# Weight pairs for q, k and v made by ScalarE and DVE instead of GpSimd

## What was changed

```diff
+            def weight_hi(kind, g, j):
+                if kind == "q":
+                    act.wait_ge(scale_q, g + 1)
+                    sl = q_cols(g, j)
+                    copy(wq[g % 2][0][:, sl], raw_q[:, sl], group_pair(s_q, g)[:, 0:1]).then_inc(wq_hi, 1)
+                elif kind == "kv":
+                    act.wait_ge(scale_kv, 2 * g + 2)
+                    copy(kv_part(wkv[g % 2][0], g, j), kv_part(raw_kv, g, j), group_pair((s_k, s_v)[j], g)[:, 0:1]
+                         ).then_inc(wkv_hi, 1)
...
                 if n == 20:
                     square_lora()
+                for chunk in weight_chunks(n):
+                    weight_hi(*chunk)
...
+            def weight_low(kind, g, j):
+                if kind == "q":
+                    dve.wait_ge(wq_hi, KC * g + j + 1)
+                    sl = q_cols(g, j)
+                    scaled_low(wq[g % 2][1][:, sl], raw_q[:, sl], group_pair(s_q, g)[:, 0:1], wq[g % 2][0][:, sl]
+                               ).then_inc(wq_done, 1)
...
                     lora_add(lora)
                     norm_stats(2, lora)
+                for chunk in weight_chunks(n):
+                    weight_low(*chunk)
...
-                for chunk in weight_chunks(n):
-                    weight_chunk(*chunk)
+                for kind, g, j in weight_chunks(n):
+                    if kind == "o":
+                        o_chunk(g, j)
```

More of the change, by code:

```diff
@@ L240, in build @@
         ctx_hi, ctx_lo = sem("ctx_hi"), sem("ctx_lo")
-        wq_hi, wq_scaled, wq_done = sem("wq_hi"), sem("wq_scaled"), sem("wq_done")
-        wkv_hi, wkv_scaled, wkv_done = sem("wkv_hi"), sem("wkv_scaled"), sem("wkv_done")
+        wq_hi, wq_done = sem("wq_hi"), sem("wq_done")
+        wkv_hi, wkv_done = sem("wkv_hi"), sem("wkv_done")
         wo_scaled, wo_done = sem("wo_scaled"), sem("wo_done")
@@ L295, in kv_part, with group_pair @@
             return chunks(w[:, 0:KC * L.kvw], KC)[:, :, j * L.hd:(j + 1) * L.hd]
+        def group_pair(s, g):
+            return s[:, 2 * (g % 2):2 * (g % 2) + 2]
         def lora_part(w, j):
@@ L932, in _ @@
             for k in range(KC):
-                q_block_hi(k)
+                weight_hi("q", 0, k)
             for j in range(2):
-                kv_block_hi(j)
+                weight_hi("kv", 0, j)
             context_hi(0)
@@ L1178, in lora_add @@
                                          ALU.mult, ALU.add).then_inc(lora_added, 1)
+            def weight_low(kind, g, j):
[4 more added lines that the diff above has]
+                               ).then_inc(wq_done, 1)
+                elif kind == "kv":
+                    dve.wait_ge(wkv_hi, 2 * g + j + 1)
+                    scaled_low(kv_part(wkv[g % 2][1], g, j), kv_part(raw_kv, g, j), group_pair((s_k, s_v)[j], g)[:, 0:1],
+                               kv_part(wkv[g % 2][0], g, j)).then_inc(wkv_done, 1)
             def step(n):
@@ L1255, in _ @@
             for k in range(KC):
-                q_block_low(k)
+                weight_low("q", 0, k)
             for j in range(2):
-                kv_block_low(j)
+                weight_low("kv", 0, j)
             norm_low(0, 1)
@@ L1425, in scale_pair @@
                 return power(out, mean.to_broadcast([P, 2]), both_half[:, :])
-            def group_pair(s, g):
-                c = 2 * (g % 2)
-                return s[:, c:c + 2]
             def k_eps(g, tiles):
@@ L1474, in split, with o_chunk @@
                 pool.tensor_tensor(lo, raw, hi, ALU.subtract).then_inc(done, 1)
[L1476 to L1494, removed]
+            def o_chunk(g, j):
+                if g >= 2:
+                    pool.wait_ge(y_done, NT * (g - 1))
+                sl = slice(j * D, (j + 1) * D)
+                split(raw_o[:, sl], [w[:, sl] for w in wo[g % 2]], group_pair(s_o, g)[:, 0:1],
+                      wo_scaled, o_blocks(g) + j + 1, wo_done)
             def context_scales(i, tiles):
```

## The program it belongs to

```python
x = x + tanh(g_xattn[0]) * L0_xattn(layernorm(x), ctx, Wq, Wk, Wv, Wo, q_norm_w, k_norm_w)  # 32 heads, 8 kv heads, head_dim 128
x = x + tanh(g_ffn[0])   * L0_ffn(layernorm(x), A, B, Wr, br)     # 8 experts of rank 16, softmax router
x = x + tanh(g_xattn[1]) * L1_xattn(layernorm(x), ctx, Wq, Wk, Wv, Wo)  # 16 heads, 4 kv heads, head_dim 96
x = x + tanh(g_ffn[1])   * L1_ffn(layernorm(x), W_gate, W_up, W_down)   # silu(gate) * up, 1792 wide

def xattn(latents, context, ...):
    kv = concat([context, latents], axis=1)
    q, k, v = latents @ Wq, kv @ Wk, kv @ Wv          # L0 also: rms_norm of q and k
    probs = softmax(q @ k.T * scale)                  # 4 query heads per kv head
    return (probs @ v) @ Wo
```

## Baseline

| | |
|---|---|
| time, median of 3 runs | 1288.46 us (1287.38 to 1291.2) |
| profiled execution: its time, its span | 1286.45 us, 1284.3 us |
| busy TensorE (PE) | 1167.1 us, 91% |
| busy DVE | 856.5 us, 67% |
| busy ScalarE (ACT) | 764.3 us, 60% |
| busy GpSimd (POOL) | 804.0 us, 63% |
| mean granted TensorE clock | 0.965 of full speed |

### Its profile

How to read it: one execution, slowest core, us unless ns; L and a number is a source line. 1 busy time by engine, 2 the same in 40 slices (tenths; PEclk the granted TensorE clock), 3 DMA queues, 4 the chain that set the end, 5 groups by cost and what they waited for, 6 DMA issues and landing times. The chain is left out here.

```text
span 1284.3 us, 22940 instructions
## 1 busy us (share of the span) xinstructions
PE 1167.1 (91%) x7263; PEld 728.5 (57%) x7263; DVE 856.5 (67%) x1973; ACT 764.3 (60%) x2599; POOL 804.0 (63%) x966
## 2 busy tenths in 40 slices
PE   7668899999789999999999987789899997799998
PEld 5435556556456566566566655556576675455554
DVE  5557567676467577667676788887688876753434
ACT  6656667677557677677677654466566764522221
POOL 4788979978978978889889765247376640100000
PEclk8889999999889999999999998999999998899999
DMA  7534455553544465465645533437957567300000
GB/s 235 130 74 91 93 119 103 120 120 87 107 110 88 115 124 127 88 139 119 120 100 112 111 71 82 84 75 149 259 117 163 118 152 129 70 12 1 33 1 33
DMA packets 391256, 134.32 MB, mean 105 GB/s; under 512 B 365408, under 2 KB 375904, under 8 KB 391136
## 3 DMA queue, kind: packets, MB, share of 16 engines
q1 hardware_dynamic: 389280, 129.19, 46.2%
q0 software_dynamic: 1856, 3.67, 1.3%
HBM read 39.21 MB, written 2.10 MB: 32 GB/s over the span
## 5 line engine op out<-in xcount | busy, mean ns | idle before, releaser
L1009 DVE SCALAR_TENSOR_TENSOR pieces<-probs,rs,pieces 128x256 f16<-128x256 f32 x384 | 219.6, 630 | 7.3 <-ACT pieces L761 5.4
L761 ACT ACTIVATE pieces<-probs,rs 128x256 f16<-128x256 f32 x384 | 164.8, 512 | 71.6 <-DVE rs L1126 69.2
L846 ACT ACTIVATE probs<-bank,nb,rq 128x256 f32<-128x256 f32 x256 | 141.1, 560 | 64.4 <-DVE nb L1116 64.4
L1111 DVE TENSOR_REDUCE mx<-bank 128x2 f32<-128x512 f32 x192 | 131.1, 683 | 30.7 <-PE bank L476 30.2
L1407 POOL CAST k_rows<-kn 128x256 f16<-128x256 f32 (+1 forms) x96 | 37.7, 392 | 177.8 <-DVE kn L1098 105.6
L474 PE MATMUL bank<-wo_hi,oT 128*128 128x512 f16 x352 | 138.6, 394 | 5.3 <-issue 5.3
L474 PE MATMUL bank<-wq,xT_hi 128*128 128x512 f16 (+1 forms) x384 | 139.6, 363 | 0.0
L475 PE MATMUL bank<-wq,xT_hi 128*128 128x512 f16 (+1 forms) x384 | 139.3, 363 | 0.0
L476 PE MATMUL bank<-wq,xT_lo 128*128 128x512 f16 (+1 forms) x384 | 139.0, 362 | 0.0
L764 ACT ACTIVATE junk<-bank 128x128 bf16<-128x128 f32 x384 | 101.4, 286 | 62.2 <-PE bank L476 62.1
L475 PE MATMUL bank<-wo_lo,oT 128*128 128x512 f16 x352 | 138.1, 392 | 0.0
(11 more groups left out here) (198 smaller groups left out, 3135.4 us busy)
## 6 DMA issues: line engine op xcount, KB each, us to landing
raw_o<-in_wo_a SPq DMA_DIRECT2D x8, 1024.0 KB, 6.5
raw_q<-in_wq_a SPq DMA_DIRECT2D x7, 1024.0 KB, 6.1
raw_kv<-in_wkv_a SPq DMA_DIRECT2D x8, 512.0 KB, 3.8
turned<-pieces SPq DMA_TRANSPOSE x192, 2.8
raw_q<-in_wq_c SPq DMA_DIRECT2D x4, 768.0 KB, 5.1
raw_o<-in_wo_c SPq DMA_DIRECT2D x4, 768.0 KB, 5.9
down_rest<-in_down_t POOLq DMA_DIRECT2D x2, 1024.0 KB, 9.7
ff_in<-in_gate_t SPq DMA_DIRECT2D x1, 1792.0 KB, 7.5
```

The lines of the kernel that those rows point to most:

```text
L761: return act.activation(out, in_, ACT.Copy, scale=scale)
L846: act.activation(probs[:, h, :], bank[h // 2][:, (h % 2) * KV:(h % 2 + 1) * KV], ACT.Exp, bias=nb[:, h:h + 1], scale=scale, accum_out=sums ...
L1009: return dve.scalar_tensor_tensor(out, in_, scale, hi, ALU.mult, ALU.subtract)
L1111: dve.tensor_reduce(mx[:, pr], chunks(bank[i][:, :], 2), AX.X, ALU.max, negate=True).then_inc(mx_done, 1)
```

## A guess before measuring

The prediction took TensorE to pace the first layer, except two-chunk steps bound by GpSimd's chain of waits. It summed 1288.5 - 30 + 5, rounded down a little to 1261 us, with a range of 1245 to 1279 us.

## Measured

The kernel now needs 3.9% less time.

The changed kernel takes 1239.6 us (median of 3 runs, 1237.02 to 1239.84) against 1288.46 us: 49 us less, a ratio of 0.9611 with a 95% interval of 0.958 to 0.9641. Forecast were 1261 us, at best 1245.

What follows compares the result with a forecast made beforehand.

Steps and rivals of the forecast that it cites:

- In steps with two chunks GpSimd sets the pace; the change brings it below TensorE.: First-layer steps splitting two weight chunks: GpSimd's round of 12.62 us falls to about 8.5 us, below TensorE's some 10 us.
- Gain: 25 us of waits and 5 us of clock, 30 us.: First layer: 25 of 27.5 us of TensorE's waits for kn go, granted clock returns 5; about 30 us gained.
- The clock term: First layer: waits lower the granted clock (0.965 on average); fewer of them give back another 5 us or so.
- The wait term: First layer: of TensorE's 27.5 us in 15 waits for DVE's kn, say 25 us go.
- Only the waits listed under kn would go.: First layer: the wait gain was taken from TensorE's 27.5 us of waits for kn, say 25 us.
- All 66 chunks counted alike, in an average two-chunk step.: First-layer steps splitting two chunks: the change takes about 4 us of GpSimd time out of each round.
- The additions vanish in ordinary steps and cost 5 us at the start of the second layer.: One ScalarE and one DVE operation in 66 steps disappear, except six to eight chunks at 0.7 us, 5 us in all.
- The way to a slower kernel: All 66 steps grow by both additions, 1.27 us: 84 us less 30 gained, about 1342 us; half that effect, about 1300.
- The sum was rounded down by 2.5 us, from 1263.5 to 1261 us, for GpSimd chunks at the boundary of the layers.: Boundary of the layers: GpSimd chunks also stood in the chain there, so the sum was rounded down a little.

## Review

### Why the kernel became faster, and by twice what was forecast

The kernel took 1239.6 us after the change and 1288.5 us before, against a forecast of 1261 us. The main cause: GpSimd's one queue overflowed in certain steps, and the small norms at its end held up TensorE by way of kn, DVE's step that frees a PSUM bank. The evidence is a pair of runs. With thirty chunks put back on GpSimd in steps where it has no other chunk, the kernel took 1240.2 us, as with the full change (1239.6); with thirty others put back, in steps where (but for three) an output-weight chunk is split too, it took 1277.7 us. GpSimd's busy time was the same in both, 655.8 and 654.5 us. TensorE waited 5.0 us for DVE's kn in the one and 24.3 us in the other. (The second thirty are also of another kind, k, v and last q chunks; no run separates kind from place.)

Point by point:

- *In steps with two chunks GpSimd sets the pace; the change brings it below TensorE.* Right. A round of GpSimd's work, from one small norm `kr` to the next, fell from 12.6 to 10.4 us, TensorE's own time, and the waits for kn from 27.5 to 4.3 us.
- *Gain: 25 us of waits and 5 us of clock, 30 us.* This is the step that failed; the mechanism held, the sum was mis-sized. The 49 us measured and the at least 5 to 8 us that the additions cost make 54 to 57 us or more in place of 30. The clock term was the worst: by the mean granted clock up to (1 - 0.965) x 1284.3 = 45.0 us were lost before and (1 - 0.976) x 1235.2 = 29.6 us after, so about 15 us came back, three times the guess; TensorE's busy time, with the same matmuls, fell by 17.3 us. It was readable ahead: the stops behind GpSimd of 4.6 and 4.0 us in steps 24 and 25 each go with 6.8 us at a granted clock of 0.50, and 27.3 us at that level lay in steps 4 to 57, all gone after the change. A run that only filled waits with idle transposes, GpSimd's work unchanged, took 1281.3 us against 1288.7 us: 7.4 us by the medians (4.1 us by the profiled spans) without any relief of GpSimd. The wait term was short too: TensorE's idle time fell by 31.8 us, additions included, where 25 were forecast. The page "TensorE: Matmul & The Clock Gate" of the Trainium skill, section "HAM oscillation — how this bites in real kernels", tells of the same double price: after each wait its matmuls start at half rate, and half of that time is lost on top of the wait. The traces here agree for the stops of 4.6 and 4.0 us, each with 6.8 us at half rate; not every shorter wait was followed by any.
- *Only the waits listed under kn would go.* TensorE's idle time fell by 31.8 us, 23.2 of it under kn; 4.0 us stood under "issue". One of these, 2.4 us in step 22, seems to be GpSimd's lateness by another way, as far as the order of the queues tells: SyncE issues the transposes of `pieces`, for which TensorE waited, behind the transpose of `k_rows`, which it issued at 316.28 us, right when GpSimd had finished `k_rows` at 316.25.
- *All 66 chunks counted alike, in an average two-chunk step.* The gain sat in a few places. In steps 22 to 25, where GpSimd splits the LoRA weights too, the kernel became 13.9 us shorter. With the six chunks of group 1 moved alone it took 1280.0 us; with the two k and v chunks of steps 22 and 23 moved as well, 1267.0 us. These 8 of 66 chunks give 21.7 us of the 49. The prediction priced no stretch of the first layer by itself.
- *The additions vanish in ordinary steps and cost 5 us at the start of the second layer.* Half right. With the added operations cut to 8 columns the kernel took 1232.0 us, so they cost at least 5 to 8 us (cut short, the two for a q chunk still took 0.30 and 0.26 us of 0.73 and 0.75). Up to step 60 what was cut cost nothing. The prices in the prediction, 0.59 and 0.68 us, were those of operations that read PSUM; these read SBUF and took 0.73 and 0.75 us. And at the layer's start, steps 60 to 68, the kernel became 2.7 us shorter; the additions were paid for later: steps 69 to 89 took 188.6 us with them and 184.4 us with them cut short. As those steps took 188.2 us before, GpSimd's relief, of which little was expected there, must have brought nearly the same back.
- *The way to a slower kernel: every step grows by the two additions.* It did not happen. Most steps of the first layer last 10.4 us, TensorE's time, as the undisturbed ones did before.
- *The sum was rounded down by 2.5 us, from 1263.5 to 1261 us, for GpSimd chunks at the boundary of the layers.* No row gave this term. Together with the 5 us of additions it would have made the boundary 2.5 us longer; steps 60 to 68 became 2.7 us shorter.

The strongest rival was contention between GpSimd and DVE. DVE's times on SBUF fit it: its operation nb went from 250 to 171 ns. "SBUF — State Buffer" of the Trainium skill, section "Who interferes with whom", says that a DVE instruction with two SBUF inputs contends with a GpSimd instruction that reads SBUF, and one with at most one SBUF input, outside the modes that use two ports, does not. The traces agree: `pieces`, with both inputs in SBUF, went from 630 to 583 ns, `q_rows`, with one input in PSUM, stayed at 688 and 691 ns. But it was not on the path of the first layer: with `pieces` at 660 ns the kernel took 1240.2 us (thirty chunks back where GpSimd had room), with 569 ns 1277.7 us (thirty back where it had none). `nb` was fast in the first of these and slow in the second, 172 and 240 ns, but it stayed at 242 and 243 ns when two chunks at the LoRA split gave 13 us; and four steps in a row at TensorE's pace lasted 41.70 us in both kernels, though DVE spent 1.62 us more on these operations before the change.

What stays open: how the 49 us split exactly between waits and clock, since a faster TensorE also waits longer behind a saturated queue, whether the kind of chunk matters beside its place, and why the additions cost most after step 69.

### What to carry to other kernels

Sum a queue step by step, not as a busy share: GpSimd was busy 63% of the span, and yet its overflow in single steps held everything up. If such a queue stands in the chain, move the work that meets other work in a step, since work in steps with room is free to stay. When pricing a wait of TensorE, add what the half-clock time behind it costs, and read the windows around the worst steps before trusting an average.

### What the runs showed of the hardware that had not been expected

- Waits of the same size did not cost the same: a TensorE gap of 2.0 us before 449.2 us was followed by 3.4 us at half clock, and a like one before 537.8 us by none.
- ScalarE's scaled copy of 128x512 fp32 took 728 ns from SBUF and 598 ns from PSUM (`q_rows`); DVE's multiply-subtract took 745 and 691 ns.
- The mean of DVE's `pieces` was not set by the amount of GpSimd's work alone: 660 and 569 ns at 655.8 and 654.5 us of it, with other chunks put back.
